# Feed-forward of a transformer block: hidden activation transposed uncentred by chunks of a whole batch, bias as a 128-row product

## The chip, the cores and the metric

One core of one Trainium2 chip runs the whole program. The metric is the device time of one execution in microseconds (us), the median of several runs. Engines are PE (TensorE, matrix products; its weight loads are listed as PEld), DVE (VectorE), ACT (ScalarE), POOL (GpSimd) and SP (which issues most DMAs). Each engine works through its own list in order and waits on semaphores.

## What is computed

The block has 32 batches of 512 tokens with 256 channels. The second half, the feed-forward, is what changes:

```
h = _layernorm(x, axis=-1) * (1 + cb) + sb
x = x + gb * _L0_ffn_ref(h, L0_ffn_ln1_g, L0_ffn_ln1_b, L0_ffn_w1, L0_ffn_b1, L0_ffn_ln2_g, L0_ffn_ln2_b, L0_ffn_w2, L0_ffn_b2)
...
h = layer_norm(x, ln1_g, ln1_b)
h = jnp.einsum('bsd,hd->bsh', h, ternary_quant(w1)) + b1
h = jax.nn.gelu(h, approximate=False)
h = layer_norm(h, ln2_g, ln2_b)
out = jnp.einsum('bsh,dh->bsd', h, ternary_quant(w2)) + b2
```

All is float32. The hidden width is 1024. The attention half before it is left as it is.

## The kernel before

`adaln_block` runs `attention_phase` over all batches and then `ffn_phase` over all batches, with a barrier between; activations pass through `x1_rows` in device memory. In `ffn_phase` a batch is four tiles of 128 tokens. Products are exact to float32 by two parts: each activation is split into a rounded `_hi` part (type fp32r) and the rest, `_lo`, and both are multiplied with the ternary weights `tern1` and `tern2`, which are exact.

The order of the work is written out by hand: each engine has a `body(b, ...)` with a loop over four steps `t`, one per tile, and what it does for which batch in which step stands there. A batch goes through these stages. DVE takes mean and variance of x (L1119, L1123), POOL makes the inverse deviation by `pow` (L981, L983), DVE normalises (L1129, `f_xh`), POOL multiplies by scale and adds shift (L1019, L1022), and the same again for the second layer norm (`f_h`). PE transposes the result (L1204), ACT applies gain and bias of the norm (L1047), DVE rounds it (L1136) and POOL takes the rest (L1008).

Then by tiles: the up product (L1239 to L1243) is, for each half of 512 hidden columns, one product of two rows (`ones2` by `bias1`, the bias in two parts) and four of 128 rows. ACT applies gelu and sums the row (L1079). DVE makes minus the mean (L1160) and centres and applies the gain in one pass over 1024 columns (L1164, `f_uc`); ACT sums the squares about the mean (L1072). PE transposes the tile in eight 128x128 pieces into one tile `ut_ps` of 1024 columns (L1228), ACT rounds it (L1062), DVE takes the rest (L1171), and PE does the down product, 16 instructions of 256 columns (L1256, L1257), into one of two halves of `down_ps`. DVE scales and gates (L1152) and POOL adds to `f_base` (L1001), which it filled with x and the constant row (L1030, L1033). In step t PE does the transposes of the tile two before, the up product of the current one and the down product of the tile three before. Most batches run in a hardware loop of two batches a turn.

Of the kernel before, what the change touches and what calls it, by code (L numbers as in the profile page):

```python
# [12 lines left out]
P = 128  # L13
# [810 lines left out]
def ffn_phase(nc, io, keep, ctx):  # L824

# [6 lines left out]
    def sem(name):  # L838
# [15 lines left out]
    h_lo = [sb(f"f_hlo{i}", [P, KC, T], F32R) for i in range(2)]
    stats = sb("f_stats", [P, NT, 6])
# [3 lines left out]
    usum = [sb(f"f_usum{i}", [P, 1]) for i in range(2)]  # L859
    minus_mean = [sb(f"f_mm{i}", [P, 1]) for i in range(2)]  # L860
    usq = [sb(f"f_usq{i}", [P, 1]) for i in range(2)]
    squares = sb("f_squares", [P, HID])
    uve = [sb(f"f_uve{i}", [P, 1]) for i in range(2)]
    urs = [sb(f"f_urs{i}", [P, 1]) for i in range(NT)]
    u_act = [sb(f"f_u{i}", [P, HID]) for i in range(2)]
    u_c = [sb(f"f_uc{i}", [P, HID]) for i in range(2)]
    u_hi = [sb(f"f_uhi{i}", [P, HID], F32R) for i in range(2)]
    u_lo = [sb(f"f_ulo{i}", [P, HID], F32R) for i in range(2)]
    y = [sb(f"f_y{i}", [P, C]) for i in range(2)]
    tern1, tern2 = sb("tern1", [P, KC * HID], F32R), sb("tern2", [P, KH * C], F32R)  # L870
    inv_scale, scale = keep["inv_scale"], keep["scale"]
    b1_two, b1_s, b1_hi, bias1 = sb("b1_two", [2, HID]), sb("b1_s", [2, HID]), sb("b1_hi", [2, HID], F32R), sb("bias1", [2, HID], F32R)
    ones2 = sb("ones2", [2, P], F32R)
    minus_row1 = sb("minus_row1", [2, 1])
    gain2 = sb("gain2", [P, HID])
    ln1_g, ln1_b = sb("ln1_g", [P, KC]), sb("ln1_b", [P, KC])
    g2, ln2_b, b2_all = sb("g2", [P, HID]), sb("ln2_b", [P, KH]), sb("b2_all", [P, C])
    shift_l = sb("shift_l", [P, KH, P])
    tmp_c, const_row = sb("tmp_c", [P, C]), sb("const_row", [P, C])
    up_ps = [pb(f"up_ps{i}", 2 * 512) for i in range(2)]  # L880
    ut_ps = pb("ut_ps", 2 * 512)
    down_ps = pb("down_ps", 2 * C)
# [12 lines left out]
    xh_ok, scaled_ok, h0_ok, h1_ok, gc_ok, base_ok = (sem("f_" + n) for n in ("xh", "scaled", "h0", "h1", "gc", "base"))  # L895
    xt_ok, hf_ok, hhi_ok, hlo_ok = (sem("f_" + n) for n in ("xt", "hf_ok", "hhi_ok", "hlo_ok"))
    up_ok, gelu_ok, mean_ok, usq_ok, uve_ok, urs_ok, uc_ok, ut_ok, uhi_ok, ulo_ok, down_ok, y_ok, out_ok, pow_ok = (
        sem("f_" + n) for n in ("up", "gelu", "mean", "usq", "uve_ok", "urs_ok", "uc", "ut", "uhi_ok", "ulo_ok", "down", "y_ok", "out_ok", "pow"))

    const_in, tern_in, chain, shift_ok, const_ps_ok, const_ok, row_ok = (  # L900
        sem("f_" + n) for n in ("const_in", "tern_in", "chain", "shift", "const_ps", "const", "row"))
# [4 lines left out]
    FIRST, LAST = 4, NB - 2  # L906

    def there(n):
        return not isinstance(n, int) or 0 <= n < NB

    def iterations(eng, body):
        for b in range(-2, FIRST):
            body(b, b // 2, b % 2)
        with eng.Fori(0, (LAST - FIRST) // 2) as i:
            for par in range(2):
                body(i * 2 + (FIRST + par), i + FIRST // 2, par)
        for b in range(LAST, NB + 1):
            body(b, b // 2, b % 2)

    def previous(b, t):  # L920

        return (b, t - 1) if t else (b - 1, NT - 1)

    def back(b, t, steps):

        for _ in range(steps):
            b, t = previous(b, t)
        return b, t

    def tile_of(b, t):  # L930
        return NT * b + t

    with nc.Block() as block:
        @block.sync
        def _(sp):
            def constants():
                for a, n in ((ln1_g, "ln1_g"), (ln1_b, "ln1_b"), (ln2_b, "ln2_b")):
                    sp.dma_start(a[:, :], io[n]).then_inc(const_in, 16)
                sp.dma_start(b1_two[:, :], io["b1"].partition_broadcast(2)).then_inc(const_in, 16)
                sp.dma_start(g2[:, :], io["ln2_g"].partition_broadcast(P)).then_inc(const_in, 16)  # L940
                sp.dma_start(b2_all[:, :], io["b2"].partition_broadcast(P)).then_inc(const_in, 16)
                sp.dma_start(tern1[:, :].bitcast(F32), io["tern"][:, 0:KC * HID]).then_inc(tern_in, 16)
                sp.dma_start(tern2[:, :].bitcast(F32), io["tern"][:, KC * HID:]).then_inc(tern_in, 16)

            def body(b, hb, par):
                odd = 1 - par
                if there(b + 2):

                    wait(sp, xh_ok, b + 1)
                    sp.dma_start(x1[par][:, :, :], x1_d[b + 2]).then_inc(x1_in[par], 16)  # L950
                    wait(sp, h0_ok, b + 1)
                    sp.dma_start(shift_scale[par][:, :, :],
                                 mod_rows[b + 2, 3 * C:5 * C].rearrange("(a c) -> a c", a=2).partition_broadcast(P)).then_inc(ss_in[par], 16)
                if there(b):

                    wait(sp, out_left[par], 16 * hb)
                    sp.dma_start(base[par][:, :, :], x1_d[b]).then_inc(base_in[par], 16)
                if isinstance(b, int) and b == -2:
                    constants()
                if there(b + 1):  # L960

                    wait(sp, y_ok, NT * b)
                    sp.dma_start(gate[odd][:, :], mod_rows[b + 1, 5 * C:6 * C].partition_broadcast(P)).then_inc(gate_in[odd], 16)
                if there(b - 1):
                    sp.wait_ge(out_ok, NT * b)
                    sp.dma_start(out_d[b - 1], base[odd][:, :, :]).then_inc(out_left[odd], 16)

            iterations(sp, body)
            for i in range(2):
                sp.wait_ge(out_left[i], 16 * (NB // 2))  # L970

        @block.gpsimd
        def _(pool):
            pool.memset(half_pow[:, :], -0.5).then_inc(pow_ok, 1)
            pool.wait_ge(pow_ok, 1)

            def rstd(i, n):

                pool.wait_ge(ag_ok[i], n + 1)
                wait_apart(pool, (xh_ok, h1_ok)[i], n, passed[0])  # L980
                pool.tensor_scalar(ve[i][:, :], mv[i][:, :, 1], EPS, None, ALU.add).then_inc(ve_ok[i], 1)  # L981
                pool.wait_ge(ve_ok[i], n + 1)
                pool.tensor_tensor(rs[i][:, :], ve[i][:, :], half_pow[:, :], ALU.pow).then_inc(rs_ok[i], 1)  # L983

            def body(b, hb, par):
                odd = 1 - par
                n = b + 1
                for t in range(NT):
                    mb, mt = previous(b, t)
                    if there(mb):  # L990

                        tile = tile_of(mb, mt)
                        pool.wait_ge(usq_ok, tile + 1)
                        wait_apart(pool, y_ok, tile - 3, passed[0])
                        pool.tensor_scalar(uve[mt % 2][:, :], usq[mt % 2][:, :], 1.0 / HID, EPS, ALU.mult, ALU.add).then_inc(uve_ok, 1)  # L995
                        pool.wait_ge(uve_ok, tile + 1)
                        pool.tensor_tensor(urs[mt][:, :], uve[mt % 2][:, :], half_pow[:, 0:1], ALU.pow).then_inc(urs_ok, 1)  # L997
                    if there(b - 1):

                        pool.wait_ge(y_ok, tile_of(b - 1, t) + 1)  # L1000
                        pool.tensor_tensor(base[odd][:, t, :], base[odd][:, t, :], y[t % 2][:, :], ALU.add).then_inc(out_ok, 1)  # L1001
                    if there(n) and t == 0:
                        rstd(1, n)
                    if there(n) and t >= 2:
                        j = t - 2
                        pool.wait_ge(hhi_ok, 2 * n + j + 1)
                        wait(pool, up_ok, NT * (n - 1))
                        pool.tensor_tensor(h_lo[odd][:, :, 2 * P * j:2 * P * j + 2 * P], hf[j][:, :, :],  # L1008
                                           h_hi[odd][:, :, 2 * P * j:2 * P * j + 2 * P].bitcast(F32),
                                           ALU.subtract).then_inc(hlo_ok, 1)  # L1010
                    if there(b + 2) and t == 1:
                        rstd(0, b + 2)
# [347 lines left out]
```

## Time and profile before

| | us |
|---|---|
| median of three runs | 2690.23 (2690.05 to 2692.48) |
| the profiled execution, whole time | 2687.75 |
| its span, first to last instruction | 2685.6 |
| PE, DVE, ACT, POOL busy in the span | 2539.5, 2048.6, 1452.0, 1141.6 |

The profile is one execution. "Busy" is the time in which an engine had an instruction in work; instructions of PE overlap each other by a good part of their length, so for PE the distance between starts counts and not the length. The first 1801 us are attention, the rest is the feed-forward.

### The profile page before, as it was taken

The numbers are of one execution on the slowest core, as the hardware profiler recorded it, in microseconds if no ns is written. First come the engines' busy times: TensorE is split into PE (matmuls) and PEld (weight loads), VectorE is DVE, ScalarE is ACT, GpSimd is POOL, SyncE is SP. The second block draws the span as 40 slices with busy tenths as digits, with TensorE's granted clock in tenths as the row PEclk, the third lists the DMA queues.
The fourth block names the chain that finished last, engine by engine and source line by source line (L and its number), as shares of the span: only waits on it lengthen the run. The fifth ranks groups of instructions, "written<-read, shape, count | busy, mean of one in ns | idle before, by whom it ended". The sixth has DMA issues, their size and how long they took to land. (4 is left out here: it accounts for less than half of the span.)

```text
span 2685.6 us, 63560 instructions
## 1 busy us (share of the span) xinstructions
PE 2539.5 (95%) x23598; PEld 1716.8 (64%) x23598; DVE 2048.6 (76%) x4279; ACT 1452.0 (54%) x2574; POOL 1141.6 (43%) x1301
## 2 busy tenths in 40 slices
PE   4999999999999999999999999968999999999998
PEld 3666666666666666666666666646777777777776
DVE  5677777777677767776777777638898989898995
ACT  1455555555555555555555555534555555555554
POOL 2122322232223222322222222127888888888885
PEclk7899999999999999999999999988999999999999
DMA  6233323332333233323333333221222222222221
GB/s 217 78 88 93 108 77 95 92 107 78 93 94 106 78 94 94 105 80 93 94 104 80 94 93 95 67 85 60 87 61 86 62 84 69 77 79 68 85 63 50
DMA packets 202787, 235.98 MB, mean 88 GB/s; under 512 B 38162, under 2 KB 146194, under 8 KB 202292
## 3 DMA queue, kind: packets, MB, share of 16 engines
q1 hardware_dynamic: 193348, 228.23, 30.3%
q0 software_dynamic: 9200, 4.47, 0.7%
q8 instruction: 162, 2.65, 0.4%
q14 instruction: 77, 0.63, 0.1%
HBM read 92.85 MB, written 35.85 MB: 48 GB/s over the span
## 5 line engine op out<-in xcount | busy, mean ns | idle before, releaser
L363 ACT ACTIVATE probs<-ex_bank 128x512 f32<-128x512 f32 x1280 | 741.8, 603 | 757.1 <-PE ex_bank L686 751.2
L643 PE MATMUL mx_bank<-k_st,q_st 63*128 63x256 f32 (+2 forms) x2048 | 716.7, 406 | 35.7 <-DVE row_max L533 12.0
L665 PE MATMUL ex_bank<-q_st,k_st 64*128 64x256 f32 (+2 forms) x2048 | 708.9, 403 | 0.8 <-ACT probs L363 0.6
L307 POOL DMA_DIRECT2D q_st<-neg_max x256 | 141.1, 554 | 901.5 <-PE ex_bank L686 834.5
L643 PEld LDWEIGHTS mx_bank<-k_st,q_st 63*128 63x128 f32 x2048 | 361.9, 187 | 242.3 <-issue 162.6
L528 DVE TENSOR_REDUCE row_max<-mx_bank 128x1 f32<-128x512 f32 x512 | 341.6, 684 | 187.6 <-PE mx_bank L686 187.1
L686 PE MATMUL mx_bank<-masks 64*128 64x64 bf16 (+1 forms) x3584 | 427.6, 200 | 0.0
L686 PE MATMUL ex_bank<-masks 64*128 64x64 bf16 (+1 forms) x3584 | 423.6, 199 | 0.0
L705 PE MATMUL pv_bank<-probs,v_ones 128*32 128x512 f32 (+3 forms) x4096 | 381.4, 445 | 0.1
L665 PEld LDWEIGHTS ex_bank<-q_st,k_st 64*128 64x128 f32 x2048 | 360.2, 185 | 7.5 <-ACT probs L363 3.0
L530 DVE TENSOR_REDUCE row_max<-mx_bank 128x1 f32<-128x128 f32 x512 | 147.3, 288 | 217.9 <-PE mx_bank L686 217.7
L531 DVE TENSOR_REDUCE row_max<-mx_bank 128x1 f32<-128x384 f32 x512 | 279.7, 546 | 0.0
L686 PEld LDWEIGHTS mx_bank<-masks 64*128 64x128 bf16 x3584 | 202.2, 96 | 109.9 <-issue 33.1
L1164 DVE SCALAR_TENSOR_TENSOR f_uc<-f_u,f_mm,gain 128x1024 f32<-128x1024 f32 x128 | 255.2, 1994 | 4.5
L1256 PE MATMUL down_ps<-tern,f_ulo 128*128 128x256 f32 x1024 | 251.4, 283 | 0.9 <-DVE f_y L1152 0.9
L1257 PE MATMUL down_ps<-tern,f_uhi 128*128 128x256 f32 x1024 | 251.4, 284 | 0.0
L1062 ACT ACTIVATE f_uhi<-ut_ps 128x1024 fp32r<-128x1024 f32 x128 | 131.3, 1026 | 221.3 <-PE ut_ps L1228 221.3
L1242 PE MATMUL up_ps<-tern,f_hlo 128*128 128x512 f32 x512 | 231.4, 452 | 0.0
L686 PEld LDWEIGHTS ex_bank<-masks 64*128 64x128 bf16 x3584 | 201.2, 95 | 46.9 <-issue 25.2
L1243 PE MATMUL up_ps<-tern,f_hhi 128*128 128x512 f32 x512 | 204.2, 399 | 0.0
L533 DVE TENSOR_REDUCE row_max<-mx_bank 128x2 f32<-128x512 f32 x256 | 169.3, 683 | 38.3 <-PE mx_bank L686 35.4
L1256 PEld LDWEIGHTS down_ps<-tern,f_ulo 128*128 128x128 f32 x1024 | 193.6, 189 | 7.0 <-DVE f_ulo L1171 1.1
(153 smaller groups left out, 5302.3 us busy)
## 6 DMA issues: line engine op xcount, KB each, us to landing
q_st<-dense_q_hi SPq DMA_DIRECT2D x512, 64.0 KB, 2.1
k_st<-dense_k_hi SPq DMA_DIRECT2D x512, 64.0 KB, 2.1
x<-in_x SPq DMA_DIRECT2D x32, 512.0 KB, 5.0
q_st<-dense_q_lo SPq DMA_DIRECT2D x256, 64.0 KB, 2.1
k_st<-dense_k_lo SPq DMA_DIRECT2D x256, 64.0 KB, 2.1
res<-in_x SPq DMA_DIRECT2D x32, 512.0 KB, 4.4
x_rows<-res SPq DMA_DIRECT2D x32, 512.0 KB, 3.6
f_x<-x_rows SPq DMA_DIRECT2D x32, 512.0 KB, 4.4
```

The costliest lines, as they stand in the source:

```text
L363: act.activation(probs[g % 2][:, u, :], ex_bank[u % 2][:, :], ACT.Exp).then_inc(exp_ok, 1)
L528: ins = dve.reduce_max(out[:, v // 2, side, 3:4], bank[:, :], AX.X)
L531: ins = dve.reduce_max(out[:, v // 2, side, 2:3], bank[:, P:512], AX.X)
L643: pe.matmul(bank[:, at:at + keys], q_st[q][rows, pair, P * block_:P * block_ + P], k_st[q][rows, pair, 0:keys], start=(half == 0), stop=False)
L665: pe.matmul(bank[:, at:at + T - first], k_st[q][rows, pair, P * keys:P * keys + P], q_st[q][rows, pair, first:T], start=(half == 0), stop= ...
L686: ins = pe.matmul(blocks, rows_of, moving, start=False, stop=(half == 1))
L705: ins = pe.matmul(pv_bank[g % 2][32 * hh:32 * hh + 32, P * keys:T], v_ones[q][:, keys, HG * g + hh, :], moving, start=(keys == 0), stop=(k ...
L1164: dve.scalar_tensor_tensor(out=u_c[mt % 2][:, :], in0=u_act[mt % 2][:, :], scalar=minus_mean[mt % 2][:, 0:1], in1=gain2[:, :], op0=ALU.add ...
L1242: pe.matmul(out, h_lo[par][:, k, tok], w, start=False, stop=False)
L1243: ins = pe.matmul(out, h_hi[par][:, k, tok], w, start=False, stop=(k == KC - 1))
L1256: pe.matmul(out, u_lo[bt % 2][:, P * i:P * i + P], w, start=(i == 0), stop=False)
L1257: ins = pe.matmul(out, u_hi[bt % 2][:, P * i:P * i + P], w, start=False, stop=(i == KH - 1))
```

## The change

`ffn_phase` is rewritten. Its parts:

- The unit of transposition is a chunk of 128 hidden columns for all 512 tokens of a batch: four 128x128 transposes into `ut_ps[c % 2]` of 512 columns. The activation `u` is kept for two whole batches and transposed as gelu left it.
- The gain of the second norm is applied while the transposed chunk is read: ACT rounds it times `gain2` (L1017), DVE takes the rest (L1148). The mean is subtracted after the down product (L1154), by `mean_row`, minus a 1024th of the gained column sums of the weights. The squares' sum on ACT takes the row sum as its bias (L1033).
- The gain of the first norm is applied in the same way while `xt_ps` is read (L1025, L1143); its bias goes into the up product's bias row. `f_hf`, `f_uc` and the work on them are gone, as are POOL's rest (L1008) and its two small instructions per tile, in whose place there is one per batch on each of DVE and POOL.
- ACT instead of DVE normalises x (L1048).
- The bias product has 128 rows: `ones` is 128x128 and `bias1` has zeros below its two rows.
- The stages lie further apart: PE does in step t chunks 2t and 2t+1 of the batch before, the up product of tile t, and the down product of tile t of the batch two before. The down product has one place only, `down_ps[:, 0:C]`.
- Before the loop PE multiplies constants: 4 products for the bias (L1254) and 16 for the constant and mean rows (L1259), where it was 8. The statistics of x of the first batch stand ahead of the constants on DVE. There is no hardware loop; all batches are written out.

```diff
@@ PE, in each step t
-                            pe.matmul(out, ones2[:, :], bias1[:, 512 * half:512 * half + 512], start=True, stop=False)
+                    pe.matmul(out, ones[:, :], bias1[:, 512 * half:512 * half + 512], start=True, stop=False)
...
+            for b in BATCHES:
+                for t in range(NT):
+                    if there(b - 1):
+                        transpose_u(b - 1, 2 * t)
+                    if there(b):
+                        up(b, t)
+                    if there(b - 1):
+                        transpose_u(b - 1, 2 * t + 1)
+                    if t in (0, 2) and there(b + 1):
+                        transpose_h(b + 1, t // 2)
+                    if there(b - 2):
+                        down(b - 2, t)
@@ ACT
+                act.activation(u_hi[n % 2][:, c, :], ut_ps[c % 2][:, :], ACT.Copy, scale=gain2[:, c:c + 1]).then_inc(uhi_ok, 1)
...
+                act.activation(h_hi[n % 2][:, k, :], xt_ps[:, :], ACT.Copy, scale=ln1_g[:, k:k + 1]).then_inc(hhi_ok, 1)
...
+                    ins = act.activation(xh[:, t, :], x1[n % 3][:, t, :], ACT.Identity, bias=minus_mr[:, t:t + 1],
+                                         scale=rs[0][:, t:t + 1])
@@ DVE
-                        dve.scalar_tensor_tensor(out=u_c[mt % 2][:, :], in0=u_act[mt % 2][:, :], scalar=minus_mean[mt % 2][:, 0:1],
-                                                 in1=gain2[:, :], op0=ALU.add, op1=ALU.mult).then_inc(uc_ok, 1)
...
+                dve.scalar_tensor_tensor(out=u_lo[n % 2][:, c, :], in0=ut_ps[c % 2][:, :], scalar=gain2[:, c:c + 1],
+                                         in1=u_hi[n % 2][:, c, :].bitcast(F32), op0=ALU.mult, op1=ALU.subtract).then_inc(ulo_ok, 1)
...
+                dve.scalar_tensor_tensor(out=down_ps[:, 0:C], in0=mean_row[:, :], scalar=usum[n % 4][:, t:t + 1],
+                                         in1=down_ps[:, 0:C], op0=ALU.mult, op1=ALU.add).then_inc(mean_ok, 1)
```

On PE, before, one step in the middle of the feed-forward: transposes (`ut_ps`), bias (`bias,ones`), up product, then the down product.

```order
L1228 MATMUL ut_ps<-ident,f_uc 128x128 x8
L1239 MATMUL up_ps<-bias,ones 128x512
L1242 MATMUL up_ps<-tern,f_hlo 128x512
L1243 MATMUL up_ps<-tern,f_hhi 128x512
L1242 MATMUL up_ps<-tern,f_hlo 128x512
L1243 MATMUL up_ps<-tern,f_hhi 128x512
L1239 MATMUL up_ps<-bias,ones 128x512
L1242 MATMUL up_ps<-tern,f_hlo 128x512
L1243 MATMUL up_ps<-tern,f_hhi 128x512
L1242 MATMUL up_ps<-tern,f_hlo 128x512
L1243 MATMUL up_ps<-tern,f_hhi 128x512
L1256 MATMUL down_ps<-tern,f_ulo 128x256
```

On PE, after, the same place:

```order
L1236 MATMUL ut_ps<-ident,f_u 128x128 x4
L1224 MATMUL up_ps<-bias,ones 128x512
...
L1227 MATMUL up_ps<-tern,f_hlo 128x512
L1228 MATMUL up_ps<-tern,f_hhi 128x512
L1236 MATMUL ut_ps<-ident,f_u 128x128 x4
L1246 MATMUL down_ps<-tern,f_ulo 128x256
```

The eight transposes are in two groups of four, one behind the up product; the number of each kind per batch is as before.

On DVE, before, two steps in the middle (`f_uc` is the centred tile, `f_y` the gated result):

```order
L1152 SCALAR_TENSOR_TENSOR f_y<-down_ps,f_urs,f_gate 128x256
L1160 TENSOR_SCALAR f_mm<-f_usum 128x1
L1164 SCALAR_TENSOR_TENSOR f_uc<-f_u,f_mm,gain 128x1024
L1171 TENSOR_TENSOR f_ulo<-ut_ps,f_uhi 128x1024
L1129 TENSOR_SCALAR f_h<-f_h,f_mv,f_rs 128x256 x4
L1119 BN_STATS f_stats<-f_x 128x6 x4
L1123 BN_AGGR f_mv<-f_stats 128x2 x4
L1152 SCALAR_TENSOR_TENSOR f_y<-down_ps,f_urs,f_gate 128x256
```

On DVE, after, the last step of a batch:

```order
L1154 SCALAR_TENSOR_TENSOR down_ps<-mean_row,f_usum,down_ps 128x256
L1148 SCALAR_TENSOR_TENSOR f_ulo<-ut_ps,gain,f_uhi 128x512
L1164 SCALAR_TENSOR_TENSOR f_y<-down_ps,f_urs,f_gate 128x256
L1143 SCALAR_TENSOR_TENSOR f_hlo<-xt_ps_f,ln_g,f_hhi 128x512
L1137 TENSOR_SCALAR f_h<-f_h,f_mv,f_rs 128x256 x4
L1120 TENSOR_SCALAR f_ve<-f_mv 128x4
L1148 SCALAR_TENSOR_TENSOR f_ulo<-ut_ps,gain,f_uhi 128x512
```

The pass over `f_uc` is gone; what takes the down product out of its one place (L1154, L1164) has a chunk's rest between its two halves.

On DVE, after, at the start of the feed-forward, the constants that wait for PE's products of constants, and the first instructions behind them:

```order
L1091 SCALAR_TENSOR_TENSOR b_s<-b_two,scale,up_ps 2x1024
L1093 CAST b_hi<-b_s 2x1024
L1094 TENSOR_SCALAR bias<-tern 128x1024
L1095 SCALAR_TENSOR_TENSOR bias<-b_hi,minus_row,b_s 2x1024
L1097 SCALAR_TENSOR_TENSOR const_row<-down_ps,inv_scale,b_all 128x256
L1099 TENSOR_SCALAR mean_row<-down_ps 128x256
L1137 TENSOR_SCALAR f_h<-f_h,f_mv,f_rs 128x256 x4
```

Before, the bias did not depend on PE, and the first tile `f_h` was normalised without a wait for a product of constants.

## Rows read from the trace of the kernel before

**Rows 1.** Windows view: busy of each engine (instructions), granted clock, DMA share.
```profile
1860.00:2660.00 800.00, 753.29 (x4357) 584.90 (x4358) 718.46 (x1245) 468.19 (x727) 679.78 (x662) 1.00 0.24 72
```
**Rows 2.** Timeline of PE, one step: start, length, instruction, count, [idle before].
```profile
2223.11 1.06 PE L1228 MATMUL ut_ps<-ident,f_uc 128*128 128x128 f32 x8 [0.57 <-DVE f_ulo L1171]
2224.10 0.50 PE L1239 MATMUL up_ps<-bias,ones 2*128 2x512 f32 x1
2224.53 0.50 PE L1242 MATMUL up_ps<-tern,f_hlo 128*128 128x512 f32 x1
2224.86 0.40 PE L1243 MATMUL up_ps<-tern,f_hhi 128*128 128x512 f32 x1
2225.10 0.40 PE L1242 MATMUL up_ps<-tern,f_hlo 128*128 128x512 f32 x1
...
2227.11 0.28 PE L1256 MATMUL down_ps<-tern,f_ulo 128*128 128x256 f32 x1
...
2229.03 1.04 PE L1228 MATMUL ut_ps<-ident,f_uc 128*128 128x128 f32 x8
2230.00 0.50 PE L1239 MATMUL up_ps<-bias,ones 2*128 2x512 f32 x1
```
**Rows 3.** Timeline of PE, the transposes of two batches in a row.
```profile
2210.51 0.65 PE L1204 MATMUL xt_ps_f<-ident,f_h 128*128 128x128 f32 x4 [1.16 <-DVE f_h L1129]
...
2216.04 1.03 PE L1228 MATMUL ut_ps<-ident,f_uc 128*128 128x128 f32 x8
2216.91 0.60 PE L1204 MATMUL xt_ps_f<-ident,f_h 128*128 128x128 f32 x4
...
2237.07 0.65 PE L1204 MATMUL xt_ps_f<-ident,f_h 128*128 128x128 f32 x4 [1.09 <-DVE f_h L1129]
```
**Rows 4.** Groups on DVE by shape, 2100 to 2500: busy, mean ns | idle before.
```profile
L1164 DVE SCALAR_TENSOR_TENSOR f_uc<-f_u,f_mm,gain 128x1024 f32<-128x1024 f32 x60 | 122.0, 2033 | 2.1
...
L1129 DVE TENSOR_SCALAR f_xh<-f_x,f_mv,f_rs 128x256 f32<-128x256 f32 x60 | 41.2, 749 | 0.0
```
**Rows 5.** One line's instructions each, on DVE, whole span: ns min/median/max.
```profile
L1171 DVE TENSOR_TENSOR f_ulo<-ut_ps,f_uhi x128: 1208/1214/1225, 1843.7 to 2676.5; 128x1024 fp32r<-128x1024 f32 x128
...
L1152 DVE SCALAR_TENSOR_TENSOR f_y<-down_ps,f_urs,f_gate x128: 468/472/487, 1853.7 to 2680.4; 128x256 f32<-128x256 f32 x128
...
L1164 DVE SCALAR_TENSOR_TENSOR f_uc<-f_u,f_mm,gain x128: 1283/1286/3451, 1836.6 to 2670.5; 128x1024 f32<-128x1024 f32 x128
...
L565 DVE TENSOR_TENSOR attn_lo<-misc,attn_hi x64: 678/680/692, 186.7 to 1790.1; 128x512 fp32r<-128x512 f32 x64
```
**Rows 6.** The same view of three lines on ACT.
```profile
L1079 ACT ACTIVATE f_u<-up_ps,inv_scale x128: 1108/1117/1126, 1834.0 to 2668.0; 128x1024 f32<-128x1024 f32 x128
...
L1062 ACT ACTIVATE f_uhi<-ut_ps x128: 1024/1025/1037, 1841.2 to 2675.4; 128x1024 fp32r<-128x1024 f32 x128
...
L384 ACT ACTIVATE attn_hi<-misc x64: 597/598/599, 185.5 to 1789.4; 128x512 fp32r<-128x512 f32 x64
```
**Rows 7.** Timeline at the start of the feed-forward, PE and DVE.
```profile
1814.30 5.40 PE L1218 MATMUL down_ps<-tern,shift_l 128*128 128x256 f32 x16 [17.36 <-DMA tern<-tern]
...
1822.26 1.38 DVE L1129 TENSOR_SCALAR f_h<-f_h,f_mv,f_rs 128x256 f32<-128x256 f32 x4 [1.58 <-POOL f_rs L983]
...
1828.52 0.76 PE L1239 MATMUL up_ps<-bias,ones 2*128 2x512 f32 x1 [1.82 <-POOL f_hlo L1008]
...
1831.21 0.79 PE L1239 MATMUL up_ps<-bias,ones 2*128 2x512 f32 x1
```
**Rows 8.** Timeline at the end, PE and DVE.
```profile
2670.59 0.36 PE L1256 MATMUL down_ps<-tern,f_ulo 128*128 128x256 f32 x1
2670.78 0.28 PE L1257 MATMUL down_ps<-tern,f_uhi 128*128 128x256 f32 x1
...
2678.27 0.36 PE L1256 MATMUL down_ps<-tern,f_ulo 128*128 128x256 f32 x1 [0.94 <-DVE f_y L1152]
...
2680.45 0.48 DVE L1152 SCALAR_TENSOR_TENSOR f_y<-down_ps,f_urs,f_gate 128x256 f32<-128x256 f32 x1 [2.32 <-PE down_ps L1257]
```

More of the change, by code:

```diff
@@ L905, in ffn_phase, with before @@
     mod_rows = io["mod_rows"]
-    FIRST, LAST = 4, NB - 2
+    BATCHES = range(-5, NB + 4)
     def there(n):
[L909 to L920, printed above, removed]
-        return (b, t - 1) if t else (b - 1, NT - 1)
[L924 to L931, printed above, removed]
+        return 0 <= n < NB
+    def before(b, t):
+        return (b, t - 1) if t else (b - 1, NT - 1)
     with nc.Block() as block:
@@ L1036, in _ @@
-            iterations(pool, body)
+            for b in BATCHES:
+                for t in range(NT):
+                    n, last = before(b - 2, t)
+                    if there(n):
+                        if t == 1:
+                            pool.wait_ge(base_ok, n + 1)
+                        add_out(n, last)
+                    if t == 0 and there(b - 1):
+                        add_constant(b - 1)
+                    if t == 1 and there(b + 2):
+                        inverse_std(1, b + 2)
+                    if t == 1 and there(b + 3):
+                        scale_x(b + 3)
+                    if t == 2 and there(b + 3):
+                        shift_x(b + 3)
+                    if t == 3 and there(b + 4):
+                        inverse_std(0, b + 4)
+                    if t == 3 and there(b - 1):
+                        inverse_std_u(b - 1)
@@ new lines, in normalise_x @@
+            def normalise_x(n, tiles):
+                act.wait_ge(mmr_ok, n + 1)
+                wait(act, scaled_ok, n)
+                for t in tiles:
+                    ins = act.activation(xh[:, t, :], x1[n % 3][:, t, :], ACT.Identity, bias=minus_mr[:, t:t + 1],
+                                         scale=rs[0][:, t:t + 1])
+                if t == NT - 1:
+                    ins.then_inc(xh_ok, 1)
+            for b in BATCHES:
+                for t in range(NT):
+                    if there(b - 1):
+                        round_u(b - 1, 2 * t)
+                    if t in (1, 3) and there(b + 1):
+                        round_h(b + 1, t // 2)
+                    n, last = before(b, t)
+                    if there(n):
+                        square(n, last)
+                    if there(b):
+                        gelu(b, t)
+                    if there(b - 1):
+                        round_u(b - 1, 2 * t + 1)
+                    if t < 2 and there(b + 3):
+                        normalise_x(b + 3, (2 * t, 2 * t + 1))
@@ new lines, in variance_u, with minus_mean_over_std @@
+            def variance_u(n):
+                dve.wait_ge(usq_ok, NT * (n + 1))
+                wait(dve, urs_ok, n)
+                dve.tensor_scalar(uve[:, :], usq[n % 2][:, :], EPS * float(HID) ** 3, None, ALU.add).then_inc(uve_ok, 1)
+            def minus_mean_over_std(n):
+                dve.wait_ge(rs_ok[0], n + 1)
+                wait(dve, xh_ok, n)
+                dve.scalar_tensor_tensor(out=minus_mr[:, :], in0=mv[0][:, :, 0], scalar=-1.0, in1=rs[0][:, :],
+                                         op0=ALU.mult, op1=ALU.mult).then_inc(mmr_ok, 1)
@@ new lines, in scale_and_gate @@
+            def scale_and_gate(n, t):
+                tile = NT * n + t
+                if t == 0:
+                    dve.wait_ge(urs_ok, n + 1)
+                    dve.wait_ge(gate_in[n % 3], 16 * (n // 3 + 1))
+                wait(dve, out_ok, tile - 1)
+                dve.wait_ge(mean_ok, tile + 1)
+                dve.scalar_tensor_tensor(out=y[t % 2][:, :], in0=down_ps[:, 0:C], scalar=urs[n % 2][:, t:t + 1],
+                                         in1=gate[n % 3][:, :], op0=ALU.mult, op1=ALU.mult).then_inc(y_ok, 1)
@@ L1166, in body @@
-                    bb, bt = back(b, t, 2)
-                    if there(bb):
-                        tile = tile_of(bb, bt)
-                        dve.wait_ge(uhi_ok, tile + 1)
-                        wait(dve, down_ok, tile - 1)
-                        dve.tensor_tensor(u_lo[bt % 2][:, :], ut_ps[:, :], u_hi[bt % 2][:, :].bitcast(F32),
-                                          ALU.subtract).then_inc(ulo_ok, 1)
-                    if there(n) and t == 0:
-                        dve.wait_ge(h0_ok, n + 1)
-                        if not isinstance(n, int) or n > 0:
-                            dve.wait_ge(h1_ok, n)
-                            dve.wait_ge(ag_ok[0], n + 1)
-                        statistics(1, n, h0)
```

519 lines of the change are left out of this document (254 added, 265 removed).

## The prediction

> **What bounds the kernel now.** The change touches only what runs after 1801 us of the profiled execution, so I look there first with the windows view. In the 800 us of its steady part PE is busy for 753, DVE for 718, POOL for 680 and ACT for 468 [rows 1]: PE is the bound by a little, with DVE close behind. The granted clock is 1.00 there, the higher of the two levels (2.4 GHz). The timeline of PE then tells what the time is made of. A batch takes 26.56 us: the same transpose starts at 2210.51 and at 2237.07 [rows 3]. One step without a stall takes 5.90 (transposes at 2229.03 less 0.97 for the next bias product at 2230.00, and so on back to 2224.10 [rows 2]): 0.97 for eight transposes up to the first bias product, 3.01 for the ten products of the up part (2224.10 to 2227.11), 1.92 for the 16 of the down part (2227.11 to 2229.03). Four steps are 23.6, the two groups of four `xt_ps_f` transposes add about 1.1, and the rest of the 26.56, about 1.9, is idle time: 1.1 to 1.2 while PE waits for DVE's `f_h` [rows 3], 0.57 for DVE's `f_ulo` [rows 2], and remainders of the same kind. So there are two things to gain: the products themselves and the stalls.
>
> **The bias product.** Two successive products of 128 rows start 0.24 us apart (2224.86, 2225.10). The bias product of two rows starts at 2224.10, its successor only 0.43 later, and that one's successor 0.33 later [rows 2]. Ten products at 0.24 would be 2.40; they take 3.01, so 0.61 per tile goes to the two bias products. With 128 rows in `ones` and `bias1` all ten are of one shape. I charge them 0.24 each: the bias product does not become shorter in columns, but the change of shape is gone. That is 4 x 0.61 = 2.4 us per batch. The bounds: nothing (the time is due to something else than the two rows), and the whole 0.61.
>
> Here a rule speaks against the change. The Trainium skill, page "TensorE: Matmul & The Clock Gate", says in the section on loading the stationary operand that the time goes by the columns and not by the contraction rows, and in its closing table that a single product of 32 rows takes the time of one of 128. By that rule the two-row product never cost more than any other and the edit is worth nothing. The gaps of this trace differ between the shapes, so I follow the trace and keep the rule as a rival.
>
> **The transposes.** Their number is unchanged, 32 for `u` and 8 for `h` per batch. Eight take 0.87 when other transposes follow (2216.04 to 2216.91 [rows 3]), 0.109 each. They are now cut into groups of four with other products on either side. What a switch costs shows at the end of the kernel: the first down product behind transposes is followed after 0.19 (2670.59 to 2670.78) where 0.12 is usual (1.92/16) [rows 8], so 0.07 for each of two switches per step.
>
> **PE per batch after.** Up 4 x 2.40 = 9.6, down 4 x 1.92 = 7.7, transposes 40 x 0.109 = 4.4, switches 8 x 0.07 = 0.6: 22.2 us, against 26.56. Without a price for switches 21.7. This holds if nobody makes PE wait.
>
> **DVE after.** Before, 718/800 of 26.56, so 23.9 us a batch. Gone: four `f_uc` at 2.03 (8.1) and four normalisations of `f_xh` at 0.75 (3.0) [rows 4], four `f_ulo` at 1.21 (4.9) [rows 5], and the two roundings of `f_h`, which I leave in the sum as a reserve. Added: eight rests of a chunk, 512 columns from PSUM; the nearest row is a rest of 512 at 0.68 (L565 [rows 5]), 5.4 in all; two rests of `f_h` of the same shape, 1.4; four mean corrections shaped like `f_y`, 0.47 each (L1152), 1.9. Sum 23.9 - 16.0 + 8.7 = 16.6 a batch. The new one has a per-partition scalar where L565 has none; L1152 has one and costs 0.47 for half the columns, so 0.68 to 0.94, and 18.7 at worst.
>
> **ACT and POOL after.** ACT was busy 468/800 of 26.56 = 15.5. Four roundings of 1.03 become eight of at most 0.60 [rows 6], +0.7; four `xh` normalisations come, each below 0.60, so +2.4 at most; the `h` work falls from four to two instructions. 18.6 at most. POOL was at 22.6 and only loses work (L1008 and six of eight small instructions). All lie below 22.2. POOL is nearest; its own length follows DVE's, since the two hold each other up: `f_uc` takes 1.29 to 3.45 us [rows 5], and this operation is the one that disappears.
>
> **Waits in the new order.** I followed one step of 5.3 to 5.6 us by these durations. (a) The first transpose of a batch waits for gelu of the last tile: up is issued by 2.9, ACT then needs 1.12 and the row sum, so it is there by 4.5 and the next step starts at 5.3: 0.8 spare. (b) The down product has one place, so down(t) needs `f_y` of t-1. In DVE's list the chunk's rest stands between the mean correction and `f_y`, and that waits for transpose (0.5) and ACT's rounding (0.6): mean at 0.1 to 0.5, rest 1.3 to 2.0, `f_y` done by 2.5. PE gets to down(t) at 3.4: 0.9 spare. Behind DVE's wait for ACT stand `f_y` and the next statistics, nothing urgent. (c) The chunk's buffer `ut_ps` is free a step later, with over 2 us spare. (d) `h1`, `xh` and the deviations are made one to three batches ahead, so the two stalls of before (for `f_h` and `f_ulo`) have no successor. What is late next is thus PE itself. The cover in (a) and (b) is the up product; where there is none (last two batches) the waits are open, see below.
>
> **Start.** PE's products of constants were 16 passes in 5.40 us at the lower clock [rows 7]; now there are 32 such passes and four products of 512, some 48 passes: 8.1 to 16.2 us, by the clock, 12 taken, so +6.6. Then five dependent DVE instructions before the first `f_h` is normalised, about 1 us each by the lengths in rows 4 and 5: +5. Before, from that normalisation (1822.26) to the first up product (1828.52) was 6.3 [rows 7]; now 6 to 8, with two rounds of transpose, round and rest. From 1814.30: 12 + 5 + 7 = 24, first up product near 1839, bounds 1834 and 1845. That the first statistics stand ahead of the constants is worth nothing, the products of constants and the weights' transfer cover them.
>
> **Filling and draining.** Batch 0 has only up products: at the lower clock 4 x 4.8 = 19, at the higher one bound by ACT's gelu and squares, 11; 16 taken. Batch 1 has no down products and is bound by ACT at 4 x 3.9: 16. Batches 2 to 31 are 30 x 22.2 = 666. Then down products alone: in the step with transposes the chain of (b) is open, 2.4 + 1.92 = 4.3 each, 17 in all; in the last four down (2.1), mean and `f_y` with their hand-overs (0.45 + 0.45 + 0.2) give 3.2 each, 13. After the last `f_y` starts it is 5.15 to the end as before (2680.45 of 2685.6 [rows 8]).
>
> **Sum.** 1839 + 16 + 16 + 666 + 17 + 13 + 5 = 2572 for the span, plus 2.15 around it (2687.75 less 2685.6) = 2574. The median before lies 2.5 above the profiled execution; rounding between the two, I give 2575.
>
> **Rivals.**
> 1. The bias product's time is not due to its two rows. For: the rule cited. Against: the gaps of 0.43 and 0.33 beside 0.24. PE then needs 22.2 + 2.4 a batch; 32 x 2.4 = 77 more: 2652. Chance 0.08.
> 2. New waits: the spare of (a) or (b), 0.8 and 0.9 us, is used up in one step in two, by ACT's normalisation of x in steps 0 and 1 or POOL's long instructions. For: ACT ends step 1 near 5.8 us, later than the step; against: nobody waits for that at once. At 1 us a batch 2605, at 2 us 2635. Chance 0.2.
> 3. Slower than before: DVE's ten rests of 512 columns suffer from POOL as `f_uc` does, which read two operands from SBUF and took up to 2.7 times its minimum. Place: L1148. DVE becomes the bound at 22.2 when a rest takes 1.24 in place of 0.68, and the kernel gets slower than before at about 1.7 (16.6 + 10 x 1.0 = 26.6). At 1.8 (0.68 x 2.7) it is 27.8 a batch, 2742. Against: L1171 and L1152, which read one operand from PSUM as L1148 does, never leave 1.21 to 1.23 and 0.47 to 0.49 in 128 instructions each, through all of POOL's work [rows 5]. Chance 0.03.
> 4. Cheaper: no price for switches and the higher clock from the constants on, 30 x 0.6 + 10 less: 2548. Chance 0.1.
>
> **Numbers.** The forecast case (2560 to 2592) has 0.59. The range goes from 2548 to 2635 and leaves out rival 1, rival 3 and little else. A difference of 0.2% is about what a measurement of this kernel can tell. Faster 0.96, same 0.01, slower 0.03.
>
> **What would show it.** In the changed profile: ten products of the up part in about 2.4 us with even gaps (bias step right); the same transpose 22.2 us apart; PE at 97% or more in the steady windows, DVE near 75%; `f_ulo` at 0.68 with a narrow spread; first up product at 1834 to 1845; last two batches taking about 30 us. A PE that waits for gelu at the first transpose, or for `f_y` before a down product, would speak for rival 2.

## The result and the profile after

| | before | after |
|---|---|---|
| median of the runs | 2691.36 us (4 runs) | 2558.7 us (4 runs, 2557.37 to 2564.64) |
| profiled execution, its span | 2687.75, 2685.6 | 2558.76, 2557.0 |
| ratio of the times | | 0.951 [0.949, 0.953] |
| one batch in the steady part | 26.56 | 21.36 |

The change takes off 4.9%, 133 us. The forecast was 2575, with a range from 2548 to 2635. All ratios compare fast runs; one of the seven runs of the kernel before that stand beside the half-centred kernels took 9427 us and is left out. The windows view of after, steady part and then the start (columns as in [rows 1]):

```profile
1880.00:2500.00 620.00, 620.00 (x4174) 561.67 (x4173) 445.77 (x1175) 499.71 (x862) 385.48 (x311) 1.00 0.29 86
1801.00:1845.00 44.00, 16.33 (x52) 9.56 (x53) 24.34 (x76) 8.77 (x15) 17.64 (x12) 0.66 0.46 150
```

PE is busy for the whole 620 us, where it was at 753 of 800 [rows 1]. DVE is at 72% (it was at 90%), and POOL at 62% (85%). The list of waits for 1900 to 2500 of after has no line for PE at all; these are its longest:

```profile
DVE f_ulo L1148 <- ACT f_uhi L1017: 168.4, 225, 2.3
POOL f_base L954 <- DVE f_y L1164: 150.5, 86, 4.8
ACT f_uhi L1017 <- PE ut_ps L1236: 86.0, 87, 1.4
```

All the others wait, PE does not. The chain of work that ended last, by engine, in shares of the whole span (section 4 of the profile's page), is PE's in the feed-forward of after:

```profile
PE 27%; ACT 1%; issue 1%; DVE 1%; DMA 0%; SPq 0%; POOLq 0%; POOL 0%; DVEq 0%; ACTq 0%
```

PE's timeline, one step without and the switch to one with `xt_ps_f` transposes (answers to [rows 2] and [rows 3]):

```profile
2200.20 0.60 PE L1236 MATMUL ut_ps<-ident,f_u 128*128 128x128 f32 x4
2200.55 0.48 PE L1224 MATMUL up_ps<-bias,ones 128*128 128x512 f32 x1
2200.87 0.40 PE L1227 MATMUL up_ps<-tern,f_hlo 128*128 128x512 f32 x1
2201.11 0.39 PE L1228 MATMUL up_ps<-tern,f_hhi 128*128 128x512 f32 x1
2201.34 0.40 PE L1227 MATMUL up_ps<-tern,f_hlo 128*128 128x512 f32 x1
...
2203.41 0.60 PE L1212 MATMUL xt_ps_f<-ident,f_h 128*128 128x128 f32 x4
2203.76 0.36 PE L1246 MATMUL down_ps<-tern,f_ulo 128*128 128x256 f32 x1
...
2205.76 0.60 PE L1236 MATMUL ut_ps<-ident,f_u 128*128 128x128 f32 x4
...
2221.56 0.60 PE L1236 MATMUL ut_ps<-ident,f_u 128*128 128x128 f32 x4
```

From 2200.20 to 2221.56 is a batch, 21.36. The bias product is followed by its successor after 0.32 instead of 0.43, and from then on after 0.24 and 0.23. DVE's groups by shape, 1900 to 2500, and ACT's rounding:

```profile
L1148 DVE SCALAR_TENSOR_TENSOR f_ulo<-ut_ps,gain,f_uhi 128x512 fp32r<-128x512 f32 x225 | 169.0, 751 | 168.4 <-ACT f_uhi L1017 168.4
L1154 DVE SCALAR_TENSOR_TENSOR down_ps<-mean_row,f_usum,down_ps 128x256 f32<-128x256 f32 x113 | 54.9, 486 | 0.9 <-PE down_ps L1247 0.9
L1017 ACT ACTIVATE f_uhi<-ut_ps,gain 128x512 fp32r<-128x512 f32 x226 | 154.7, 685 | 86.6 <-PE ut_ps L1236 86.0
```

Start and end of after, from PE's timeline:

```profile
1818.01 5.36 PE L1254 MATMUL up_ps<-tern,bias_l 128*2 128x512 f32 x8 [19.88 <-DMA tern<-tern]
1823.30 7.17 PE L1259 MATMUL down_ps<-tern,f_u 128*128 128x256 f32 x32
...
1843.36 0.80 PE L1224 MATMUL up_ps<-bias,ones 128*128 128x512 f32 x1 [1.56 <-DVE f_hlo L1143]
...
1878.17 0.66 PE L1236 MATMUL ut_ps<-ident,f_u 128*128 128x128 f32 x4 [1.93 <-ACT f_u L1041]
...
2531.47 0.39 PE L1246 MATMUL down_ps<-tern,f_ulo 128*128 128x256 f32 x1 [1.52 <-DVE f_y L1164]
```

### The profile page after: what moved, and what is told of

Its sections match the earlier page's. It is cut to its first block and busy times, and to the rows that moved or that the text cites. A ratio compares the mean times of both kernels' runs of the same rounds, so it can differ in the third digit from the quotient of the medians.

```text
span 2557.0 us, 60835 instructions
## 1 busy us (share of the span) xinstructions
PE 2437.5 (95%) x23622; PEld 1721.7 (67%) x23622; DVE 1792.0 (70%) x4281; ACT 1513.6 (59%) x2766; POOL 856.4 (33%) x949
## 5 line engine op out<-in xcount | busy, mean ns | idle before, releaser
L1148 DVE SCALAR_TENSOR_TENSOR f_ulo<-ut_ps,gain,f_uhi 128x512 fp32r<-128x512 f32 x256 | 192.3, 751 | 193.5 <-ACT f_uhi L1017 193.4
L1246 PE MATMUL down_ps<-tern,f_ulo 128*128 128x256 f32 x1024 | 260.4, 292 | 10.9 <-DVE f_y L1164 10.9
L1017 ACT ACTIVATE f_uhi<-ut_ps,gain 128x512 fp32r<-128x512 f32 x256 | 174.9, 685 | 103.1 <-PE ut_ps L1236 102.5
L1227 PE MATMUL up_ps<-tern,f_hlo 128*128 128x512 f32 x512 | 205.5, 401 | 0.0
```

The lines of the kernel that those rows point to most:

```text
L1148: dve.scalar_tensor_tensor(out=u_lo[n % 2][:, c, :], in0=ut_ps[c % 2][:, :], scalar=gain2[:, c:c + 1], in1=u_hi[n % 2][:, c, :].bitcast(F3 ...
L1227: pe.matmul(out, h_lo[n % 2][:, k, tok], w, start=False, stop=False)
L1246: pe.matmul(down_ps[:, 0:C], u_lo[n % 2][:, c, tok], w, start=(c == 0), stop=False)
```

## The experiments

Ratios in brackets are 95% intervals of the time over that of the kernel before on the same chip; a time with no ratio is a single run. Theory A is the prediction's own.

**Only the rows of the bias product.** The kernel before with `ones2` and `bias1` of 128 rows in place of two (the added rows of `bias1` are zero):

```diff
-    ... bias1 = ... sb("bias1", [2, HID], F32R)
-    ones2 = sb("ones2", [2, P], F32R)
+    ... bias1 = ... sb("bias1", [P, HID], F32R)
+    ones2 = sb("ones2", [P, P], F32R)
```

> The kernel before with the bias product alone changed: 128 rows (zeros below the two), nothing else. My theory: the two-row product costs 0.6 us per tile and 0.1 more at its entry from the transposes, so a step without stalls falls from 5.90 to about 5.2 us and a batch from 26.56 to 24.1 if DVE keeps up; DVE is busy for 23.9 of it, so part comes back as stalls: 24.3 to 25.5 per batch, 2615 to 2655 us. Rival (time of a product does not depend on its rows): no change, 2690 us.

Measured: 2691.56, ratio 0.999 [0.9975, 1.0]: nothing, or up to 0.25%, where 35 to 75 us were expected. Yet the products do become shorter. PE's timeline of this kernel:

```profile
2201.26 1.09 PE L1228 MATMUL ut_ps<-ident,f_uc 128*128 128x128 f32 x8 [2.01 <-DVE f_ulo L1171]
2202.11 0.48 PE L1239 MATMUL up_ps<-bias,ones 128*128 128x512 f32 x1
...
2204.50 0.28 PE L1256 MATMUL down_ps<-tern,f_ulo 128*128 128x256 f32 x1
...
2215.33 0.65 PE L1204 MATMUL xt_ps_f<-ident,f_h 128*128 128x128 f32 x4 [2.51 <-DVE f_h L1129]
```

The up part lasts from 2202.11 to 2204.50, so 2.39 in place of 3.01. The gain stands in the brackets: PE waits 2.01 for `f_ulo` and 2.51 for `f_h`, where it was 0.57 and 1.16 [rows 2, 3]. The windows 1900 to 2400, before and then this kernel:

```profile
1900.00:2400.00 500.00, 469.26 (x2711) 363.83 (x2709) 454.81 (x793) 291.91 (x454) 430.27 (x414) 1.00 0.25 75
```
```profile
1900.00:2400.00 500.00, 432.34 (x2719) 384.50 (x2717) 452.58 (x787) 289.76 (x454) 429.53 (x416) 0.96 0.24 75
```

PE is less busy by 37, DVE and POOL as before. So PE's list did not set the pace of the kernel before. DVE's waits in the same stretch of the kernel before name what did:

```profile
DVE f_h L1129 <- POOL f_rs L983: 34.4, 19, 1.8
DVE f_mv L1123 <- DVE f_stats L1119: 6.0, 38, 0.2
DVE f_mv L1123 <- issue: 0.2, 1, 0.2
```

DVE never waits for PE or ACT. Its own work, 454.81/500 of 26.56 = 24.2, the 1.8 a batch in which it waits for POOL's `f_rs`, and 0.3 behind statistics make up the batch but for 0.3. From here on this is theory B: the kernel before is paced by DVE's list with a detour through POOL in it, and PE waits for it.

The detour is more than an answer to DVE's own statistics. POOL in its turn waits for DVE (42.6 of the 500 us for `f_mv`, 6.4 for `f_xh`) and for ACT only 0.4. The chain that ended last, by engine, and the places of the kernel before where that chain passes from one engine to the other:

```profile
POOL 12%; issue 10%; DVE 8%; PE 1%; POOLq 0%; DVEq 0%; DMA 0%; ACT 0%
```
```profile
2208.59 1.79 DVE L1129 TENSOR_SCALAR f_h<-f_h,f_mv,f_rs 128x256 f32<-128x256 f32 x4 [1.81 <-POOL f_rs L983]
2218.35 2.39 POOL L1019 TENSOR_TENSOR f_h<-f_xh,f_ss 128x1024 f32<-128x1024 f32 x1 [0.38 <-DVE f_xh L1129]
2220.82 3.23 POOL L1022 TENSOR_TENSOR f_h<-f_h,f_ss 128x1024 f32<-128x1024 f32 x1
2235.14 1.79 DVE L1129 TENSOR_SCALAR f_h<-f_h,f_mv,f_rs 128x256 f32<-128x256 f32 x4 [1.81 <-POOL f_rs L983]
```

From 2208.59 DVE works down its list to the end of `f_xh`, 9.8 us with the hand-over. POOL takes over at 2218.35 and is busy almost without a gap (both steps of `f_h`, sums into `f_base`, `f_hlo`) until its `f_rs` lets DVE start the next `f_h` at 2235.14, 16.8 us. So the pace of the kernel before is a ring of two engines that wait for nobody outside it but for these 0.4, and the longer part of it is POOL's list. Theory B holds in that PE waits and does not set the pace; "DVE's list" is only one part of what does.

**Only the two rows taken back.** The changed kernel with the old shape of the bias product:

```diff
-                    pe.matmul(out, ones[:, :], bias1[:, 512 * half:512 * half + 512], start=True, stop=False)
+                    pe.matmul(out, ones[0:2, :], bias1[0:2, 512 * half:512 * half + 512], start=True, stop=False)
```

> The changed kernel with the bias product back at two rows (ones[0:2], bias1[0:2]), nothing else. My theory: 4 x 0.6 to 0.7 us more per batch, 21.36 becomes 23.8 to 24.1, 2559 becomes 2630 to 2645 us, and the uneven gaps 0.43 and 0.33 are back in the timeline. Rival: 2559 us.

Measured: 2663.19, ratio 0.989 [0.987, 0.991]. In the changed kernel the rows are thus worth about 104 us, more than the 77 of the sum and than the 71 to 86 expected here. PE's timeline and its weight loads in this kernel:

```profile
2207.62 0.60 PE L1236 MATMUL ut_ps<-ident,f_u 128*128 128x128 f32 x4
2208.15 0.49 PE L1224 MATMUL up_ps<-bias,ones 2*128 2x512 f32 x1
2208.57 0.50 PE L1227 MATMUL up_ps<-tern,f_hlo 128*128 128x512 f32 x1
2208.91 0.39 PE L1228 MATMUL up_ps<-tern,f_hhi 128*128 128x512 f32 x1
...
2208.15 0.18 PEld L1224 LDWEIGHTS up_ps<-bias,ones 2*128 2x128 f32 x1 [0.17 <-issue]
2208.57 0.19 PEld L1227 LDWEIGHTS up_ps<-tern,f_hlo 128*128 128x128 f32 x1 [0.24 <-issue]
```

From the transposes to the third product of the up part it is 0.53, 0.42 and 0.34, where after has 0.35, 0.32 and 0.24 (2200.20 to 2201.11). The loss is 0.18 + 0.10 + 0.10 around this product and 0.36 around the second, whose predecessor is a product: 0.74 a tile, 3.0 a batch. The batch is 24.35 against 21.36, and 32 x 3.0 is 96 of the 104. The rest was not followed up.

**64 rows, and 32.** The same edit with `[0:64, :]` and with `[0:32, :]`.

> The changed kernel with the bias product over 64 rows (two rows of bias, the rest zeros). The run with two rows took 24.3 us a batch against 21.36. Theory A (any number of rows under 128 makes PE change over and stop loading ahead): gaps of 0.42 and 0.34 again, 2658 us. Theory B (the cost grows with the rows left out): about half, 2605 us.

> The same with 32 rows. Theory A: 2658 us, as with 64 and 2. Theory B: about three quarters of the extra, 2630 us. A third: two rows are special and 32 rows cost as 128 do, 2558 us.

Measured: 2656.59 and 2660.69, one run each. (A and B in these two texts are theories on the rows, not those on the pace.) Two, 32 and 64 rows cost the same; only the full 128 are free. Either a product of fewer rows is slow in itself, or the change between fewer and 128 rows costs. The attention half of the kernel before has products of 64 rows one behind the other:

```profile
910.68 0.38 PE L665 MATMUL ex_bank<-q_st,k_st 64*128 64x256 f32 x1
910.91 0.28 PE L665 MATMUL ex_bank<-q_st,k_st 64*128 64x256 f32 x1
911.03 0.23 PE L686 MATMUL ex_bank<-masks 64*128 64x128 bf16 x1
```

(Products of 63 rows start beside them at the same moments.) The first comes behind products of 128 rows and is followed after 0.23, the second, behind one of its like, after 0.12, which is what a product of 128 rows and 256 columns takes (1.92/16). These rows speak for the change as what costs, and against the number of rows.

**No bias product.** The bias is left out of the result here, and the first product starts the sum:

```diff
-                    pe.matmul(out, ones[:, :], bias1[:, 512 * half:512 * half + 512], start=True, stop=False)
...
-                        pe.matmul(out, h_lo[n % 2][:, k, tok], w, start=False, stop=False)
+                        pe.matmul(out, h_lo[n % 2][:, k, tok], w, start=(k == 0), stop=False)
```

> The changed kernel without its bias product, so the bias is left out of the result: eight products fewer a batch. Theory (PE alone sets the pace): 21.36 - 8 x 0.233 = 19.5 us a batch, 2500 us. Rival (ACT or DVE, at 17.2 and 15.4 busy, pace it below 21, or the cover of the down product's wait runs out): 20.3, 2525 us.

Measured: 2500.98. A batch takes 19.50, so 1.86 less for eight products, 0.233 each, and PE is still busy for 500 of 500. In the changed kernel every product that goes is time gained.

**Is DVE far off now?** Each rest of a chunk is done twice, the first time into a buffer nobody reads:

```diff
+                dve.scalar_tensor_tensor(out=extra[c % 2][:, :], in0=ut_ps[c % 2][:, :], scalar=gain2[:, c:c + 1],
+                                         in1=u_hi[n % 2][:, c, :].bitcast(F32), op0=ALU.mult, op1=ALU.subtract)
```

> The changed kernel with every rest of a chunk computed twice on DVE (the first time into a tile that nobody reads): DVE gets 8 x 0.66 = 5.3 us more a batch, 20.7 of 21.4. Theory (spare of about 1 us in front of the down product, shared by two rests): f_y comes 0.7 to 1.3 later, PE waits up to 0.5 us in the steps in which DVE has most to do; 21.7 to 22.6 a batch, 2568 to 2596 us. Rival (DVE has room, nothing happens): 2558. Rival (each rest's delay goes through to PE): 24 to 26 a batch, 2640 to 2690 us.

Measured: 2623.45, ratio 0.975 [0.973, 0.977], above the theory's range (up to 2596) and below that of the second rival (from 2640). A batch takes 23.20, and DVE is busy for 481 of 500, so 22.3 of it. That is 6.9 more than the 15.4 of after (445.77/620 of 21.36), of which the eight rests are only 5.9. A row of DVE's timeline shows where more comes from:

```profile
2220.39 2.14 DVE L1126 TENSOR_SCALAR f_uve<-f_usq 128x4 f32<-128x4 f32 x1
```

This is an operation on four numbers per partition, and it takes 2.14; the 21 of the window take 2.13 on the mean, where after has 0.16 (L1125). What held it was not followed up. DVE was idle for 6.0 of a batch in after and is still idle for 0.9 here, so by estimate the change left it about 5 us of room, and 6.9 more is too much: PE then waits 1.4 a batch for `f_y`, as this row of the waits of 1900 to 2400 says:

```profile
PE down_ps L1249 <- DVE f_y L1167: 29.6, 22, 1.4
```

**Half the centring, with 2 rows and with 128.** The test of theory B in the kernel before: only half of the columns are centred (the other half is transposed uncentred, so the result is not the reference's), which takes work off DVE's list and no other.

```diff
-                        dve.scalar_tensor_tensor(out=u_c[mt % 2][:, :], in0=u_act[mt % 2][:, :], ...
+                        dve.scalar_tensor_tensor(out=u_c[mt % 2][:, 0:512], in0=u_act[mt % 2][:, 0:512], ...
-                            ins = pe.transpose(..., u_c[bt % 2][:, P * i:P * i + P], ident[:, :])
+                            ins = pe.transpose(..., (u_c if i < 4 else u_act)[bt % 2][:, P * i:P * i + P], ident[:, :])
```

> The kernel before, in which DVE centres and applies the gain to half of the 1024 hidden columns only; PE transposes the other half as gelu left it, so the result is not the reference's. DVE saves 4 x 0.53 us or more a batch (f_uc 1.28 for 1024 columns, more where POOL holds it up). New theory, since 128 rows alone gained nothing: DVE's own list paces the kernel before (it waits for nothing but POOL's deviation, 1.8 us a batch), so less DVE work shortens the batch at once, until PE at 24.7 (two rows) takes over: 24.7 to 25.0 a batch, 2630 to 2645 us. Rival (PE paces, as I had written): 2690 us.

> The same with the bias product of 128 rows as well. New theory: PE would need 21.7, DVE now sets the pace at 26.56 less the 2 to 4 us taken away: 22.6 to 24.4 a batch, 2565 to 2625 us, lower than the run with half of the columns centred and two rows. Rival (the two do not add): as that run.

Measured: 2636.2, ratio 0.979 [0.976, 0.982], and with 128 rows as well 2623.13, 0.975 [0.972, 0.978]. The windows of both, 1900 to 2400:

```profile
1900.00:2400.00 500.00, 500.00 (x2942) 394.77 (x2940) 432.88 (x862) 312.60 (x492) 424.25 (x448) 1.00 0.26 79
```
```profile
1900.00:2400.00 500.00, 445.27 (x2951) 400.76 (x2950) 454.10 (x859) 312.51 (x492) 426.49 (x450) 1.00 0.27 82
```

With this work gone the time falls at once, to 24.45 a batch, and PE is full: its bound with two rows, 24.35 in the changed kernel. Take that away with 128 rows, and PE waits again (445 of 500), while the ring closes at 24.40. One turn of it in this last kernel:

```profile
2207.30 1.79 DVE L1129 TENSOR_SCALAR f_h<-f_h,f_mv,f_rs 128x256 f32<-128x256 f32 x4 [1.81 <-POOL f_rs L983]
2216.39 2.41 POOL L1019 TENSOR_TENSOR f_h<-f_xh,f_ss 128x1024 f32<-128x1024 f32 x1 [0.23 <-DVE f_xh L1129]
2218.88 2.70 POOL L1022 TENSOR_TENSOR f_h<-f_h,f_ss 128x1024 f32<-128x1024 f32 x1
2231.63 1.79 DVE L1129 TENSOR_SCALAR f_h<-f_h,f_mv,f_rs 128x256 f32<-128x256 f32 x4 [1.82 <-POOL f_rs L983]
```

DVE's part takes 9.1 (9.8 before) and POOL's 15.2 (16.8 before). No instruction of POOL was edited, yet 1.6 of the 2.2 us came from its part: L1022, for one, fell from 3.23 to 2.70. DVE's `f_uc` of 512 columns takes 1.57 on the mean here, and 1.23 in the first of the two kernels. The two experiments thus show that work taken off DVE shortens the kernel before; they do not separate DVE's own length from POOL's.

**Smaller parts.** Both groups of `ut_ps` transposes ahead of the up product; the factors ahead of the first statistics, as before; and the kernel before with its loop written out.

> The changed kernel with both groups of four transposes of a step in front of the up product. My prediction had charged 0.07 us for each switch between transposes and products; the trace after shows none (0.35 for four transposes and 0.32 for the product behind them, 0.67, where 0.44 and 0.24 are usual, 0.68). If a switch is free: the same within 3, 2556 to 2562 us, unless the second group waits for the rest of two chunks before (0.3 to 0.5 us a step: 2600 us). If it costs 0.07: 2550 us.

> The changed kernel with DVE's first constants in front of the first statistics of x, so that part of the change is undone. Theory (PE waits for the ternary weights until 1818 and for their products until 1830, the first statistics are early by several us): no difference, 2556 to 2562 us. Rival (the statistics are on the way to the first up product): 2 us more.

> The kernel before with all batches written out in place of the hardware loop, nothing else. My theory: the loop costs PE nothing that shows (26.56 us a batch inside and outside), so 2690 us within 4. Rival: the loop's turns and register arithmetic are a part of the gain of the change: up to 0.5 us per batch, 2675 us.

Measured: grouped 2608.0 (single), 22.67 a batch. PE and its weight loads wait again, for the rest of the chunk that holds the place in `ut_ps`:

```profile
PEld ut_ps L1236 <- DVE f_ulo L1148: 25.4, 45, 0.6
```

Setting the groups apart is worth 1.3 of the 5.2 us a batch. The factors first: 2557.53 (single), no difference, so that part of the change is worth nothing. The loop written out: 2689.57, 0.9986 [0.9972, 1.0], at best 0.3%.

**Better than both.** In the changed kernel the first `f_h` is normalised ahead of the constants, the transfer of the ternary weights is asked for ahead of that of the small constants, and in the last two batches every second down product goes to `xt_ps`, which has no other use by then:

```diff
+    def place(n, t):
+        return xt_ps[:, 0:C] if n >= NB - 2 and t % 2 else down_ps[:, 0:C]
...
-                wait(pe, y_ok, NT * n + t)
+                wait(pe, y_ok, NT * n + t - (1 if n >= NB - 2 and (n, t) != (NB - 2, 0) else 0))
```

> The changed kernel with its start and end mended: the ternary weights are asked for ahead of the small constants and of the second batch; the first f_h is normalised ahead of the constants on DVE; in the last two batches the odd tiles of the down product go to the bank of xt_ps, which is free by then, so a down product need not wait for f_y of the tile before. My theory: first up product 5 to 7 us earlier than 1843.4 (weights land near 1814 and not 1818, normalisation 1.4 and transpose 1.1 beside the constants), the last two batches take 8 to 10 us less than 32; 2542 to 2548 us. Rival: the weights land no earlier since other transfers share the DMA engines, and only the end gives its part: 2550 us.

Measured: 2546.82 (2545.21 to 2549.7), 0.945 [0.944, 0.947]: faster than the changed kernel by 12 us. Nearly all of it is the end. The last `f_y` starts at 2540.70 where it was 2552.30, and these are 1.9 apart where they were 3.4. The start gave 1.0 of the 5 to 7 expected (first up product 1842.35). PE's timeline of it:

```profile
1816.47 5.56 PE L1257 MATMUL up_ps<-tern,bias_l 128*2 128x512 f32 x8 [16.22 <-DVE f_u L1087]
...
1839.67 1.11 PE L1215 MATMUL xt_ps_f<-ident,f_h 128*128 128x128 f32 x4 [7.94 <-DVE f_hlo L1145]
```

The second group of `h` transposes waits 7.94 for the first group's rest, which stands in DVE's list behind the constants that wait for PE. Normalising early was not enough, since the next two steps of the same chain were not moved.

## Why the prediction was right, and where not

- **The time** is 0.6% below the forecast, just under the forecast case (2560 to 2592) and within the range. Part of the closeness is luck: the steady batches were taken 24 us too long and the two ends 9 too short.
- **"PE is the bound by a little"** is the step that failed. The busy shares (94 and 90%) were read as a ranking. The list of waits and the chain say otherwise: DVE and POOL wait for each other only, in a ring of 26.55 us (9.8 on DVE, 16.8 on POOL), and PE's stalls of 1.9, read as a gain of their own, were the distance between PE's work and that ring. With 128 rows alone they grew from 1.7 to 4.5 (the two brackets) and the time stayed.
- **The forecast held all the same**, because it was worked out for the new state as a full sum for each engine, and not as the old time less the edits. PE's sum was then truly the largest (21.4, against 17.2 for ACT, 15.4 for DVE and 13.3 for POOL by their busy shares), which the kernel without a bias product confirms: PE is busy for 500 of 500 and the time falls by the eight products in full. POOL, called the nearest to PE, is the farthest from it: it fell from 22.6, by the work it lost and by shorter instructions (see the last section).
- **What the parts are worth** was therefore misread. "4 x 0.61 = 2.4 us per batch" is a property of PE's list: nothing before, 3.0 in the changed kernel. The reordering alone gives 1.1%, and stops at PE's 24.35; the rows alone give nothing, and stop at the ring's 26.5. Together they give 4.9%.
- **The bias product's term** was mis-sized, 0.74 and not 0.61 a tile: the sum compared only the gaps inside the up part, and the first two-row product also starts 0.18 later behind the transposes.
- **The batch**, 21.36 against 22.2: the two switches priced at 0.07 cost nothing. Entry and exit of a group of four together are 0.35 + 0.32 up to the second product, and 4 x 0.109 + 0.24 = 0.68 without any switch. That is 0.56 of the 0.84; the rest is the pitch of the 40 up products, 0.233 and not 0.24.
- **The rivals.** Rival 1 is refuted by 2, 32 and 64 rows. The rule of the Trainium skill (page "TensorE: Matmul & The Clock Gate", on loading the stationary operand) is that a weight load takes its time by the columns and not by the rows. The traces agree: 0.18 for the load of 2x128 and 0.19 for that of 128x128. That the product itself then costs no more, as the rival has it, does not hold for 2 rows beside 128. A two-row product lasts 0.49 to 0.50 by the profile, its successor 0.50, and those between equals 0.39 to 0.40. Rival 2 did not come: gelu's row sum ends at 2220.6 and the transposes start at 2221.56 (0.9 spare, predicted 0.8), and `f_y` is done at 2202.70 for a down product at 2203.76 (1.1, predicted 0.9). Rival 3 did not come either: the 128 rests of each `ut_ps` lie at 0.72 to 0.75.
- **Instruction lengths.** The rest takes 0.75 (0.68 taken, within 0.68 to 0.94), ACT's rounding 0.69, above its "at most 0.60". Neither engine sets the time, so neither cost anything. (DVE's 18.7 "at worst" counts eight of the ten rests; with all ten it is 19.2, still below PE.)
- **Start and end.** First up product 1843.4, predicted 1839 and 1845 at the latest. The weights were there 3.7 later than before, so PE's constants began at 1818.01 and not at 1814.30 [rows 7]; their own 12.5 met the 12 taken. Batch 0 took 15.7 (16), batch 1 19.1 (16): it waits for gelu, 2.73 and 1.93 at two of its transposes. The two last batches took 18.2 and 14.4 (17 and 13), the rest 4.7. So the ends cost 9 more than forecast, and the 30 steady batches 24 less (641.6 against 666).

## What to carry to other kernels

Find the pace by the waits and the chain of work, not by the highest busy share; an engine at 94% can be waiting. Look for the engine, or the ring of engines, that waits for nobody outside itself, and follow the ring once round: how long each engine holds it says where a cut can help. When two engines are near each other, work out the new state as one full sum per engine, and test each part alone as well as together, as either part alone may show nothing. Keep a run of products at the full 128 rows, padding with zeros where one has fewer, and give the drain a second place when a buffer falls idle.

## What was not expected of the hardware

- A 512-column product of 2, 32 or 64 rows between products of 128 costs PE some 0.37 us more than one of 128. The weight load of the two-row product starts together with the product (2208.15), behind a gap of 0.17, and the successor's behind one of 0.24 (2208.57); in after there is no gap before either, and the successor's load (2200.64) is 0.23 ahead of its product (2200.87). That the early load is what is lost fits these rows, but was not tested by itself.
- DVE's pass from PSUM keeps its 0.72 to 0.75 beside all of POOL's work, and an operation on 128x4 from SBUF took 2.14 in the kernel with every rest twice (0.16 in after). POOL's work also became shorter with `f_uc` gone: `f_h` (L976) 2.39 on the mean, from 3.24, and `f_base` 0.73, from 1.05. Of the two half-centred kernels, the one with the faster PE has the longer `f_uc`, 1.57 against 1.23; why was not tested.
- With 128 rows alone in the kernel before, PE idles for 68 of 500 us and the mean granted clock of the stretch is 0.96 instead of 1.00: a PE made faster ahead of a slower DVE had a lower clock as well.
